# A decoder layer: second attention's front by token halves, a bank of its own for the last four heads' output, last norm split by tile pairs

### What does this kernel compute?

```python
# 1. linear attention (H = 16, DH = 16)
q = elu(x @ Wq + bq) + 1
k, v = split(((x @ Wd + bd) @ Wu + bu))        # per head
k = elu(k) + 1
context = einsum('bthd,bthe->bhde', k, v)
z = 1 / (einsum('bthd,bhd->bth', q, k.sum(1)) + 1e-6)
x = layernorm(x + (einsum('bthd,bhde->bthe', q, context) * z) @ Wo + bo)
# 2. cross-attention
q = heads(x @ Wq.T + bq); k = heads(ctx @ Wk.T + bk); v = heads(ctx @ Wv.T + bv)
attn = softmax(q @ k.T / sqrt(16))
x = layernorm(x + (attn @ v) @ Wo.T + bo)
# 3. experts: top 2 of 4, h = relu(x @ Wi.T + lora_e), out = sum_e w_e * h_e @ Wo.T
x = layernorm(x + out)
```

### What does the change do?

It splits KS_in by feature half (a), issues the six K transfers of the first half ahead of the other six, and waits for the second half at tile 16 of the maxima. Norm 1, the transposes of x1, the first chunk of Q, its residuals and its pick for heads 0 and 1 go by halves of the tokens, and the maxima's tiles are taken in the order of `tile_at`, two token tiles of two heads at a time. Tiles 0 and 1 of norm 1 and of the last norm are applied by ScalarE, 2 and 3 by VectorE. The two chunks of the linear attention's context get a bank each and are masked one after the other. The value matmuls of the last four heads write bank MB, and the ring goes on with two banks from there. The ctxT load moves from ScalarE's queue to SyncE's. V is projected tile by tile between other work.

```diff
         LAST_BANK = (SC[0], SC[1] + 1)
-        PICK_BANK = (1, 2, 3, 0)
+        HALVES = 2 * NG
+        HT = GH // 2 * NT
+        CTX_BANK = (7, 5)
+        V_BANK = (3, 2)
+        X1T_BANK = (6, 7, 5)
+        PICK_BANK = (OB, 3, 0, 1)
+        PICK_READY = {0: 1, HT // 2: 2, HT: 3, HT + 2: 4}
         def tokens(h):
             return slice(h * T // 2, (h + 1) * T // 2)
+        def tile_at(n):
+            k, m = n // HT, n % HT
+            return k // 2, k % 2 * 2 + m // 2 % 2, m // 4 * 2 + m % 2
...
-        RING_BANK = {what: RING[at % len(RING)] for at, what in enumerate(RING_ORDER)}
+        LONG = RING_ORDER.index(("rows", HALVES - 1)) // len(RING) * len(RING)
+        RING_BANK = {what: RING[at % len(RING)] if at < LONG else RING[at % 2] for at, what in enumerate(RING_ORDER)}
+        VALUE_BANK = (OB,) * (NG - 1) + (MB,)
...
+            load(ctxT[:, :, :], c_v, ctxT_in)
...
+            def stack_K(part, a):
                 for t in range(NTERM):
-                    for a in range(2):
-                        if K_PART[t] == part:
-                            sp.dma_start(KS[t * DH:(t + 1) * DH, a * HL:(a + 1) * HL, :],
-                                         k_part[part][a * P // 2:(a + 1) * P // 2, :, :]).then_inc(KS_in, 16)
+                    if K_PART[t] == part:
+                        sp.dma_start(KS[t * DH:(t + 1) * DH, a * HL:(a + 1) * HL, :],
+                                     k_part[part][a * P // 2:(a + 1) * P // 2, :, :]).then_inc(KS_in[a], 16)
             def stack_Q(c, part, signal, count):
                 sp.wait_ge(signal, count)
                             sp.dma_start(QS[t * DH:(t + 1) * DH, a * HL + c:(a + 1) * HL:C, :],
                                          q_part[part][a * P // 2:(a + 1) * P // 2, c, :]).then_inc(QS_in[c], 16)
-            stack_K(0, khi_ready)
-            stack_K(1, kmid_ready)
-            stack_K(2, klo_ready)
-            stack_Q(0, 0, qhi_ready, 1)
-            stack_Q(0, 1, qmid_ready, 1)
-            stack_Q(0, 2, qlo_ready, 1)
-            stack_Q(1, 0, qhi_ready, 2)
+            sp.wait_ge(khi_ready, C)
+            stack_K(0, 0)
+            sp.wait_ge(kmid_ready, C)
+            stack_K(1, 0)
+            sp.wait_ge(klo_ready, C)
+            stack_K(2, 0)
+            for part in range(NSPLIT):
+                stack_K(part, 1)
+            stack_Q(0, 0, qhi_ready, 2)
+            stack_Q(0, 1, qmid_ready, 2)
+            stack_Q(0, 2, qlo_ready, 2)
+            stack_Q(1, 0, qhi_ready, 3)
             stack_Q(1, 1, qmid_pool, 1)
             stack_Q(1, 2, qlo_pool, 1)
...
-            for h in range(2):
-                rsqrt_var(0, h)
+            rsqrt_var(0, 0)
+            pool.wait_ge(ve_ready[0], 2)
+            nc.gpsimd.tensor_tensor(rstd[0][:, 2:4], vareps[0][:, 2:4], half[:, 2:4], ALU.pow).then_inc(rstd_ready[0], 1)
             step(nc.gpsimd.memset(tri[:, :, :], 1.0))
...
+            pool.wait_ge(x1_act, 2)
+            pool.wait_ge(x1_dve, 2)
+            pool.wait_ge(qlo_ready, 2)
+            add_bias(x1b, x1, bo2_row, x1b_ready)
+            for a in range(2):
+                pool.wait_ge(KS_in[a], 16 * NTERM)
...
-            act.dma_start(ctxT[:, :, :], c_v).then_inc(ctxT_in, 16)
...
-            def ln_apply(k, src, dst, h):
-                act.wait_ge(shift_ready[k], h + 1)
-                j = 2 * h + 1
-                nc.scalar.activation(dst[:, j, :], src[:, j, :], ACT.Identity, bias=shift[k][:, j:j + 1],
-                                     scale=rstd[k][:, j:j + 1]).then_inc(ln_odd[k], 1)
...
-            for h in range(2):
-                ln_apply(0, x, x1, h)
+            act.wait_ge(shift_ready[0], 1)
+            for j in range(NT // 2):
+                nc.scalar.activation(x1[:, j, :], x[:, j, :], ACT.Identity, bias=shift[0][:, j:j + 1],
+                                     scale=rstd[0][:, j:j + 1]).then_inc(x1_act, 1)
             act.wait_ge(x1T_done, 1)
-            copy(x1T[:, 0, :], ps[:, 6, :]).then_inc(x1T_act, 1)
-            def Q_high(c, bank):
-                act.wait_ge(Q_done, c + 1)
-                nc.scalar.activation(q_part[0][:, c, :], ps[:, bank, :], ACT.Identity, bias=b_q2[:, c:c + 1])\
-                    .then_inc(qhi_ready, 1)
-            def pick_copy(j):
-                act.wait_ge(picked, j + 1)
-                copy(QS[0:ROWS, slot(0, j), :], ps[0:ROWS, PICK_BANK[j], :]).then_inc(pick_ready, 1)
+            copy(x1T[:, :, tokens(0)], ps[:, X1T_BANK[0], :].rearrange("p (c t) -> p c t", c=C)).then_inc(x1T_act, 1)
+            act.wait_ge(x1T_done, 2)
+            copy(x1T[:, 0, tokens(1)], ps[:, X1T_BANK[1], tokens(0)]).then_inc(x1T_act, 1)
+            def Q_high(c, bank, ts, count):
+                act.wait_ge(Q_done, count)
+                nc.scalar.activation(q_part[0][:, c, ts], ps[:, bank, 0:ts.stop - ts.start], ACT.Identity,
+                                     bias=b_q2[:, c:c + 1]).then_inc(qhi_ready, 1)
+            def pick_copy(m):
+                act.wait_ge(picked, m + 1)
+                if m < 2:
+                    copy(QS[0:ROWS, slot(0, 0):slot(0, 1) + 1:C, tokens(m)],
+                         ps[0:ROWS, PICK_BANK[m], :].rearrange("p (j t) -> p j t", j=2)).then_inc(pick_ready, 1)
+                else:
+                    copy(QS[0:ROWS, slot(0, m), :], ps[0:ROWS, PICK_BANK[m], :]).then_inc(pick_ready, 1)
...
-            Q_high(0, 0)
-            for j in range(GH):
-                pick_copy(j)
-            Q_high(1, OB)
+            for h in range(2):
+                Q_high(0, h, tokens(h), h + 1)
+            for m in range(GH):
+                pick_copy(m)
+            Q_high(1, OB, slice(0, T), 3)
...
+                copy(O[:, (NG - 1) % 2, tokens(h)], ps[:, VALUE_BANK[NG - 1], tokens(h)]).then_inc(last_o, 1)
...
+            act.wait_ge(shift_ready[2], 1)
+            for j in range(NT // 2):
+                nc.scalar.activation(fin[:, j, :], fin[:, j, :], ACT.Identity, bias=shift[2][:, j:j + 1],
+                                     scale=rstd[2][:, j:j + 1]).then_inc(fin_act, 1)
...
+            def ctx_mask(c):
+                dve.wait_ge(ctx_done, c + 1)
+                bank = CTX_BANK[c]
+                nc.vector.tensor_tensor(ctxbd[:, c, 0:P], ps[:, bank, 0:P], blockmask[:, :], ALU.mult)
+                nc.vector.tensor_scalar(ctxbd[:, c, P:P + HL], blockmask[:, 0:P:DH], ps[:, bank, P:P + 1], None,
+                                        ALU.mult).then_inc(ctx_ready, 1)
+            dve.wait_ge(setup_pool, SETUP_MASK)
+            ctx_mask(0)
             q_sum(1)
-            dve.wait_ge(setup_pool, SETUP_MASK)
-            dve.wait_ge(ctx_done, 1)
-            acc = ps[:, 7, :].rearrange("p (c a) -> p c a", c=C)
-            for c in range(C):
-                nc.vector.tensor_tensor(ctxbd[:, c, 0:P], acc[:, c, 0:P], blockmask[:, :], ALU.mult)
-            for c in range(C):
-                last = nc.vector.tensor_scalar(ctxbd[:, c, P:P + HL], blockmask[:, 0:P:DH], acc[:, c, P:P + 1], None,
-                                               ALU.mult)
-            last.then_inc(ctx_ready, 1)
...
+            def V_rows(kt):
+                dve.wait_ge(V_done, kt // 2 * 2 + 2)
+                nc.vector.tensor_tensor(V[:, kt, :, 0:DH],
+                                        ps[:, V_BANK[kt // 2], kt % 2 * D:(kt % 2 + 1) * D].rearrange("p (h d) -> p h d", d=DH),
+                                        bv_row.rearrange("p (h d) -> p h d", d=DH), ALU.add).then_inc(V_ready, 1)
...
-            for h in range(2):
-                ln_apply(0, x, x1, h)
+            dve.wait_ge(rows_in, 16)
+            V_rows(0)
+            V_rows(1)
+            dve.wait_ge(rstd_ready[0], 2)
+            for j in range(NT // 2, NT):
+                nc.vector.tensor_scalar(x1[:, j, :], x[:, j, :], mv[0][:, j, 0:1], rstd[0][:, j:j + 1], ALU.subtract,
+                                        ALU.mult).then_inc(x1_dve, 1)
+            V_rows(2)
             dve.wait_ge(x1T_done, 2)
-            nc.vector.tensor_copy(x1T[:, 1, :], ps[:, 7, :]).then_inc(x1T_dve, 1)
-            V_rows(1, 4)
-            V_rows(0, 3)
+            nc.vector.tensor_copy(x1T[:, 1, tokens(1)], ps[:, X1T_BANK[2], tokens(0)]).then_inc(x1T_dve, 1)
+            V_rows(3)
...
+            for h in range(2):
+                ts = tokens(h)
+                dve.wait_ge(qhi_ready, h + 1)
+                nc.vector.scalar_tensor_tensor(qf[:, 0, ts], ps[:, h, tokens(0)], b_q2[:, 0:1], q_part[0][:, 0, ts], ALU.add,
+                                               ALU.subtract).then_inc(qr_ready, 1)
+                dve.wait_ge(qr_ready, h + 1)
+                nc.vector.tensor_copy(q_part[1][:, 0, ts], qf[:, 0, ts]).then_inc(qmid_ready, 1)
+                dve.wait_ge(qmid_ready, h + 1)
+                nc.vector.tensor_tensor(q_part[2][:, 0, ts], qf[:, 0, ts], q_part[1][:, 0, ts], ALU.subtract)\
+                    .then_inc(qlo_ready, 1)
...
-            for h in range(2):
```

(209 more changed lines are left out.)

20 lines of the change are left out of this document (3 added, 17 removed).

### Where does the old version spend its time?

One profiled execution on the slowest core, in us unless ns is written; L12 is line 12 of the kernel. 1 busy time (PEld: TensorE's weight loads), 2 busy tenths in 40 slices (PEclk: granted clock), 3 DMA queues, 4 the chain that ended last, 5 costly groups with the idle time before them and its releaser, 6 DMA issues.

```text
span 156.9 us, 2145 instructions; the slowest of 8 cores (155.2 to 156.9 us)
## 1 busy us (share of the span) xinstructions
PE 136.7 (87%) x748; PEld 70.5 (45%) x748; DVE 100.7 (64%) x227; ACT 71.4 (45%) x101; POOL 62.0 (40%) x100
## 2 busy tenths in 40 slices
PE   6799999996395999999989989989997998999900
PEld 2134566862140333333223322422655983699900
DVE  2006666856179789868768785358283575999881
ACT  3018305231331266775877787684307105764011
POOL 6899910740097010214466060000025300799331
PEclk9999999999999599999999999999999999999996
DMA  4899100699932325920000000000000000000003
GB/s 131 205 314 299 32 0 4 130 111 114 112 36 76 110 59 143 330 74 0 0 2 4 0 0 0 0 4 0 0 0 0 6 0 0 0 0 4 0 0 134
DMA packets 8008, 9.55 MB, mean 61 GB/s; under 512 B 2045, under 2 KB 5885, under 8 KB 7998
## 3 DMA queue, kind: packets, MB, share of 16 engines
q1 hardware_dynamic: 7294, 8.57, 24.4%
q10 hardware_dynamic: 704, 0.86, 1.9%
HBM read 5.94 MB, written 0.52 MB: 41 GB/s over the span
## 4 chain that ended last, share of the span: by engine, by line
PE 60%; DVE 12%; DMA 9%; ACT 8%; SPq 5%; issue 2%; POOL 1%; ACTq 0%; POOLq 0%; DVEq 0%
PE ps L1170 10%; PE ps L1287 7%; PE ps L1160 7%; PE ps L1309 6%; PE ps L1133 6%; DMA KS<-k_part 6%; SPq L377 5%; DVE nm L812 4%; ACT QS L573 4%; DMA w_dq<-in_attn_Wdq 4%; PE ps L1017 3%; PE ps L1011 3%; PE ps L1143 3%; PE ps L1046 2%; DVE stats L707 2%
## 5 line engine op out<-in xcount | busy, mean ns | idle before, releaser
L812 DVE TENSOR_REDUCE nm<-ps 128x1 f32<-128x512 f32 x64 | 41.0, 686 | 14.6 <-PE ps L1133 14.6
L645 ACT ACTIVATE prob<-ps 128x1024 f32<-128x1024 f32 x32 | 31.9, 1023 | 11.0 <-PE ps L1160 10.9
L1133 PE MATMUL ps<-KS,QS 96*128 96x512 bf16 x64 | 22.9, 390 | 2.5 <-DMA KS<-k_part 2.4
L1160 PE MATMUL ps<-QS,KS 99*128 99x512 bf16 x64 | 19.3, 389 | 0.7 <-ACT QS L573 0.2
L1170 PE MATMUL ps<-prob,V 128*32 128x512 f32 x128 | 16.8, 604 | 1.6 <-ACT O L573 1.1
L544 POOL TENSOR_TENSOR hid_part<-prob,hid_part 128x512 fp32r<-128x512 f32 x7 | 11.9, 1736 | 11.5 <-ACT hid_part L573 11.5
L449 POOL TENSOR_TENSOR rstd<-vareps,half 128x2 f32<-128x2 f32 x6 | 4.5, 748 | 29.9 <-DVE vareps L713 29.9
L573 ACT ACTIVATE QS<-ps 3x1024 bf16<-3x1024 bf16 (+1 forms) x11 | 9.3, 862 | 14.4 <-PE ps L1143 9.6
L1133 PEld LDWEIGHTS ps<-KS,QS 96*128 96x128 bf16 x64 | 6.3, 99 | 20.2 <-DVE nm L812 11.8
L1032 PE MATMUL ps<-warm 128*128 128x512 bf16 x42 | 14.1, 438 | 1.2 <-DVE warm L700 1.2
L1309 PE MATMUL ps<-w_out_part,hid_part 128*128 128x256 f32 x96 | 12.5, 289 | 0.0
(11 more groups left out here) (183 smaller groups left out, 212.3 us busy)
## 6 DMA issues: line engine op xcount, KB each, us to landing
KS<-k_part SPq DMA_DIRECT2D x12, 128.0 KB, 5.8
QS<-q_part SPq DMA_DIRECT2D x18, 64.0 KB, 2.6
w_i<-in_ffn_WiT SPq DMA_DIRECT2D x1, 1024.0 KB, 6.8
w_out<-in_ffn_WoT SPq DMA_DIRECT2D x1, 1024.0 KB, 10.9
xT<-in_xT SPq DMA_DIRECT2D x2, 256.0 KB, 4.2
ctxT<-in_ctxT ACTq DMA_DIRECT2D x1, 512.0 KB, 10.0
x<-in_x SPq DMA_DIRECT2D x1, 512.0 KB, 11.0
out<-x SPq DMA_DIRECT2D x2, 256.0 KB, 2.2
```

Of the source, the lines that this page charges most:

```text
L645: nc.scalar.activation(prob[:, u % PROBS, 2 * i:2 * i + 2, :], ps[:, SC[p % 2]:SC[p % 2] + 2, :], ACT.Exp, scale=SCALE).then_inc(exp_done, 1)
L812: nc.vector.reduce_max(nm[:, g % 2, t, j:j + 1], ps[:, RING_BANK["max", n], :], AX_X, negate=True)\
L1133: nc.tensor.matmul(ps[:, bank, :], QS[0:ROWS, slot(g, j), chunk(t)], KS[0:ROWS, slot(g, j), :], start=True, stop=True).then_inc(mx_done, 1)
L1160: last = nc.tensor.matmul(ps[:, SC[p % 2] + a, :], KS[0:MROWS, head, chunk(kt)], QS[0:MROWS, head, :], start=True, stop=True)
```

### How long did it take before?

| what | value |
|---|---|
| time, median of 3 (lowest, highest) | 160.1 us (159.78, 161.25) |
| profiled execution, its own time | 158.65 us |
| span of its slowest core (all cores) | 156.9 us (155.2 to 156.9) |
| TensorE matmul busy | 136.7 us, 87% |
| VectorE busy | 100.7 us, 64% |
| ScalarE busy | 71.4 us, 45% |
| GpSimd busy | 62.0 us, 40% |
| TensorE busy from 36 to 42 us | 3.47 of 6 us |
| DMA share of the 16 engines from 36 to 42 us | 1.08 |

### What was expected?

The prediction took a chain, not an engine, to bound the kernel around the change. Its terms, 5.0 + 0.5 + 0.35 = 5.9 us off 160.1, gave 154.3 us, likely 152.4 to 156.8.

### Faster or slower?

Faster: a run takes 5.9% less time than it did.

The changed kernel takes 151.53 us (median of 4, 150.24 to 151.73) against 160.68 us (159.78 to 161.67) for the kernel before in the same rounds: ratio 0.9413, 95% interval 0.9329 to 0.9496, so 8 to 10.8 us less. In some executions of a kernel a whole die shows a lower granted clock and the time is longer; the ratios, and the gains in us that are worked out from them, leave these out. The profiled executions took 158.65 and 150.24 us. All eight cores gained: their spans are 146.6 to 148.5 us, and were 155.2 to 156.9.

What follows compares the result with a forecast made beforehand.

Steps and rivals of the forecast that it cites:

- What bounds the stage, and the new start: First maximum: waits for twelve K transfers at 43.05 us; then bound by the query side, starting near 38, about 5 earlier.
- The first six K transfers: Stacking of K: twelve took 16.5 us, some 2.5 of it latency by estimate; six should be in near 36.5 us.
- The step that failed: Stage behind the first maximum: keeps 0.69 us a tile, so the whole gain of about 5 us reaches the scores.
- a colder TensorE: Strongest opposite case: late K transfers, plus interleaved picks and colder TensorE costing another microsecond; time 161 us; slower by over 1% 0.02.
- The output bank: Last four heads: value matmuls no longer wait 0.52 us for the copy of O; counted as 0.5 us.
- The last norm: Last norm's end: two VectorE tiles, 0.41 us each, end about 154.05 us instead of ScalarE's 154.40, 0.35 us sooner.
- The ctxT load and the split masks: Linear attention's context: these two edits move little, as TensorE is busy there; no gain was counted.

### Why the prediction had the start right and the stage behind it wrong

The main cause of the 9 us is that the maxima start 4.9 us sooner (43.05 to 38.15 us on the slowest cores), and that the passage behind them to the first exponential, which had been taken as unchanged, is another 2.5 us shorter. The first rests on the K transfers and the query side together. With K's transfers put back in their old order, and all twelve awaited, the changed kernel took 157.4 us instead of 151.5, and its maxima started as late as in the kernel before. With K's transfers in two halves alone, the kernel before took 3 us less (ratio 0.9814), and its maxima started 1.9 us sooner.

- What bounds the stage, and the new start: right. The first maximum waited for K, would then be bound by the query side, and was put near 38 us with the copy into QS near 37.7 us; it started at 38.15 us, and the copy ended at 38.00. The first six K transfers were forecast to be in near 36.5 us (the forecast's own terms, half of 14 us behind 26.54 + 2.5, give 36.0); they were in at 35.33 us, 2.8 us ahead of the start. Of the 4.90 us, 0.28 are the slowest core's earlier start. Counted from the issue of K's first transfer, the first maximum starts after 16.41 us before and 11.89 after (medians of eight cores), so the change gives 4.5 us here against the 5.0 forecast.
- The step that failed: "The stage behind it keeps its pace of 0.69 us a tile, so the whole gain travels on to the scores." The pace did hold (six maxima in a row took 3.78 us before and 3.68 after) and the gain travelled, but the stage is more than its tiles. From the first maximum to the first exponential it took 12.09 us before and 9.65 after (medians of eight cores). The forecast of 154.3 us, with 152.4 as the low end, put this difference at nothing.
- First missing term, 1.19 us: in the split of the first eight maxima two casts of 128x8 elements took 0.52 and 1.01 us before and 0.17 each after. The trace of the kernel before told it: each ended within 0.02 us of the end of a GpSimd instruction that had begun before it. The change finishes the projection of Q's second chunk only behind the tenth maximum, and ScalarE, which feeds GpSimd, releases the residual only at 45.99 us, after the split. One line of the change that the diff leaves out, `pool.wait_ge(nm_split, 1)`, would hold GpSimd until the split is done, but that was at 44.67 us, so here the wait was over before ScalarE's release. With that one wait added, the kernel before split in 0.79 us instead of 1.98 and took 3.3 us less, and with GpSimd's work moved into the split the changed kernel went from 0.79 to 1.98. The Trainium skill, page "SBUF — State Buffer", section "SBUF: two separate sides", says that GpSimd and a VectorE instruction in a two-port mode share one pair of ports as an exclusive lock, held for a whole instruction, while the other blocks. These rows agree: the casts waited for the end of GpSimd's instruction.
- Second missing term, about 1.35 us: the granted clock. Before, TensorE was idle from 40.8 to 43.0 and from 49.0 to 51.3 us, and at 0.59 of full speed from 51.3 to 55.5. The forecast named a colder TensorE as a risk of the change, and it was a cost of the kernel before that the change takes away. With the two stretches filled by matmuls that nothing reads, the kernel before kept the clock at 1.0 on all cores from 36 to 60 us and took 1.4 us less (158.25 us, ratio 0.9914). The Trainium skill, page "TensorE: Matmul & The Clock Gate", section "What's actually happening", has the same two levels, 1.2 GHz when idle and 2.4 GHz when busy.
- The rest of the passage has two parts. The first eight maxima take 0.46 us less (5.73 instead of 6.19 us), as half of the projection of Q's second chunk no longer stands among them: with it put back, the changed kernel took 6.58 us there. So all else in the new order costs 0.4 us; 2.4 us of pick matmuls now stand behind the first maximum, where there were 0.8, but what they cost by themselves is not shown. Behind the split it takes 0.56 us more (3.14 against 2.58 us at full clock): ScalarE copies the transposed maxima at 46.01 us, just after its two copies of Q's second chunk (done at 45.99), and the transposes too began 0.60 us behind the split instead of 0.15. With Q's second chunk projected earlier, it took 2.58 us again on the five cores that kept their clock. 0.46 + 1.19 + 1.35 - 0.56 = 2.44 us, the difference of the medians.
- The output bank: right, 0.59 us of lead between two marks, forecast 0.5. With one bank for all heads the wait of 0.51 us came back, and from the 30th exponential to the end it took 0.6 us more on every core, though the medians of the times (151.46 and 151.53 us) can't show it.
- The last norm: right in kind, 0.53 us instead of 0.35. The forecast put the end of two tiles of 0.41 us at 154.05 us; from 153.30 us, where the first one started, they come to 154.12, so its own rows gave 0.28. The two tiles on VectorE give 0.36 of what was measured (1.13 us from the end of the power to the last tile's end before, 0.77 after); the rest is the power on GpSimd ahead of them, 0.69 us instead of 0.85. Before, it ran beside a tile that VectorE applied at the same time; now VectorE waits. Timeline before:

```profile
152.31 0.41 DVE L722 TENSOR_SCALAR x<-x,mv,rstd 128x256 f32<-128x256 f32 x1
152.42 0.85 POOL L449 TENSOR_TENSOR rstd<-vareps,half 128x2 f32<-128x2 f32 x1 [1.09 <-DVE vareps L713]
```

No run changed this overlap alone, but the traces of all eight kernels agree on it: the power took 0.85 to 0.86 us each of the 64 times that it ran beside such a tile, and 0.69 to 0.71 us the other 320 times. The ctxT load and the split masks were forecast to move little, and no gain of theirs shows: the transposes of the linear attention's output began at 23.61 us instead of 23.89 on the slowest cores, but at 22.57 instead of 22.38 on the median ones, and the cores' starts vary by more than that.

The sum of the slowest cores closes: 4.90 + 2.54 + 0.59 + 0.53 = 8.56 us at the last tile, 8.41 us in the profiled executions' own times, and 9.15 us between the medians, inside the interval of 8 to 10.8.

### What carries over to other kernels?

When a change pulls a wait out of a chain, look at what the engines do around the next few steps, not only at the step that was waiting: an idle TensorE ahead of a critical matmul has a second price in the clock (1.35 us here), and moving one engine's background work in time can free another's small instructions. Read the durations of small instructions against their size. An instruction of a few elements that takes several times its usual time, and ends with another engine's instruction, is being held up, and one wait may give it back (here 3.3 us). Where eight cores count by the slowest, an event that hits some cores in some executions, as the falling clock does, needs only one of them to be paid.

### What did the runs show of the hardware that was not expected?

VectorE's casts of 128x8 elements were held until the end of a running GpSimd instruction of 128x512 elements, by up to 0.84 us for 0.17 us of work in the kernel before and by 0.90 us with the residual moved into the changed kernel's split. The kernel before paid for it twice: 1.19 us directly, and by a longer idle stretch of TensorE. One added wait, which keeps GpSimd off until the split is done, took the passage from 12.09 to 9.54 us. That run can't tell the two prices apart, since a shorter split also keeps the clock up.

Behind an idle stretch of 4.9 us (all K transfers awaited in the changed kernel) the granted clock was 0.50 from 42.3 to 46.0 us and 0.72 from 46.0 to 50.0, though TensorE was busy throughout, and this stretched the eight first maxima by 2.0 us on the median core. In the kernel before, which core lost its clock, and when, varied: on two cores it had fallen by 44 us already; on the others, and on one of these two again, it fell 0.2 to 1.6 us behind the end of the split, when TensorE was busy again.
